# Two streams of 16 sequences, 14 steps apart, behind the attention heads, with layer norms centred and scaled on GpSimd

**Trace summary.** The page is one execution under the profiler, slowest core; times in us unless marked ns, Lnnn a source line. Parts: engine busy times, 40 slices in busy tenths (PEclk is TensorE's granted clock), DMA queues, the critical chain, the costliest instruction groups (busy, mean ns, idle before and its releaser), DMA issues.

```text
span 969.8 us, 12535 instructions
## 1 busy us (share of the span) xinstructions
PE 697.6 (72%) x3718; PEld 414.4 (43%) x3749; DVE 750.4 (77%) x1063; ACT 544.5 (56%) x1218; POOL 261.6 (27%) x282
## 2 busy tenths in 40 slices
PE   0233942899899997389999999999555140577996
PEld 0232432344344444256676666666335120423442
DVE  0225926788688888769999999999677989774898
ACT  0133813988688884278778878778432184255000
POOL 7777850000000001033535545543300103100000
PEclk9985965999999999699999999999767575697899
DMA  2232110000000000100000000000000000000000
GB/s 22 23 21 24 16 12 1 0 0 0 1 0 0 0 0 1 43 1 1 2 0 0 0 0 0 0 1 1 1 0 1 0 0 0 0 1 1 1 22 22
DMA packets 18316, 5.25 MB, mean 5 GB/s; under 512 B 16336, under 2 KB 17264, under 8 KB 18288
## 3 DMA queue, kind: packets, MB, share of 16 engines
q0 software_dynamic: 3072, 2.50, 3.0%
q1 hardware_dynamic: 15216, 2.41, 1.4%
HBM read 3.84 MB, written 1.05 MB: 5 GB/s over the span
## 4 chain that ended last, share of the span: by engine, by line
PE 54%; DVE 21%; POOL 11%; issue 8%; ACT 5%; DVEq 0%; DMA 0%; ACTq 0%; POOLq 0%
POOL R L1640 10%; PE ps L570 9%; PE ps L562 5%; PE ps L563 5%; PE ps L1516 4%; PE ps L826 4%; PE ps L805 4%; PE ps L781 3%; PE ps L846 3%; PE ps L638 2%; ACT R L939 2%; DVE xc L265 1%; PE ps L807 1%; DVE R L1460 1%; PE ps L646 1%
## 5 line engine op out<-in xcount | busy, mean ns | idle before, releaser
L526 DVE TENSOR_TENSOR R<-R 128x1024 f16<-128x1024 f32 x128 | 156.8, 1225 | 36.3 <-ACT R L497 33.8
L939 ACT ACTIVATE R<-ps,R 128x128 f32<-128x128 f32 x512 | 146.4, 381 | 13.8 <-PE ps L826 8.6
L570 PE MATMUL ps<-R,F 128*128 128x512 f16 x512 | 130.8, 379 | 2.5 <-DVE R L526 2.5
L497 ACT ACTIVATE R<-ps 128x1024 f32<-128x1024 f32 x128 | 129.4, 1022 | 0.0
L562 PE MATMUL ps<-R 128*128 128x512 f16 x256 | 97.8, 382 | 5.5 <-ACT R L497 4.4
L563 PE MATMUL ps<-R 128*128 128x512 f16 x256 | 97.6, 381 | 0.0
L1017 DVE COPY R<-ps 128x512 f32<-128x512 f32 x128 | 87.6, 685 | 7.0 <-PE ps L826 6.1
L805 PE MATMUL ps<-KZ,qs 128*128 128x512 f32 x256 | 91.7, 440 | 1.3 <-ACT R L939 1.1
L1007 DVE TENSOR_REDUCE R<-ps 128x4 f32<-128x512 f32 x128 | 87.2, 682 | 5.9 <-PE ps L807 3.7
L826 PE MATMUL ps<-ident,R 128*128 128x128 f32 x512 | 77.6, 274 | 9.2 <-DVE R L1017 7.2
L495 ACT ACTIVATE R<-ps 128x1024 f16<-128x1024 f32 x64 | 65.5, 1023 | 29.4 <-PE ps L563 29.0
(11 more groups left out here) (330 smaller groups left out, 1486.8 us busy)
## 6 DMA issues: line engine op xcount, KB each, us to landing
R<-L_tok_fourier_table_dram,idx POOLq DMA_INDIRECT x32, 3.2
R<-in_L_ffn_wq_dram SPq DMA_DIRECT2D x32, 1.0 KB
R<-n_L_tok_visit_table_dram,idx POOLq DMA_INDIRECT x32, 3.0
R<-in_L_tok_emb_table_dram,idx POOLq DMA_INDIRECT x32, 3.2
F<-in_L_ffn_Wd_dram SPq DMA_DIRECT2D x2, 256.0 KB
out_dram<-h SPq DMA_DIRECT2D x1, 512.0 KB, 3.3
R<-in_L_ffn_fc_w_dram SPq DMA_DIRECT2D x16, 1.0 KB
cols<-in_L_ffn_fc_b_dram SPq DMA_DIRECT2D x16, 0.1 KB
```

The lines of the kernel that those rows point to most:

```text
L497: act.activation(e32[:, u, :].rearrange("p (b n) -> p b n", b=2), s_in, ACT.Exp, scale=1.0 / FSCALE ** 2, accum_out=racc[:, bass.ds(it * ( ...
L526: dve.tensor_tensor(el[:, u, :], e32[:, u, :], eh[:, u, :], ALU.subtract)\
L570: pe.matmul(ps[:, 2 * slot + c, :], F4[:, bass.ds(j, 1), C:3 * C].rearrange("p t c -> p (t c)"), part[:, u, c * BANK:(c + 1) * BANK], star ...
L939: last = act.activation(Pb[:, e, g * P:(g + 1) * P], ps[:, e, g * P:(g + 1) * P], ACT.Exp, bias=negmax[:, e, g:g + 1])
```

**Starting point.**

| what | value |
|---|---|
| time, median of 3 runs | 976.44 us (971.56 to 976.79) |
| the profiled execution: its time, its span | 971.56 us, 969.8 us |
| TensorE matmul busy | 697.6 us, 72% |
| VectorE busy | 750.4 us, 77% |
| ScalarE busy | 544.5 us, 56% |
| GpSimd busy | 261.6 us, 27% |
| mean granted TensorE clock | 0.88 |

**Task.**

```python
h = h + ffn0(layernorm(h))            # end of block 0; what lies behind its attention heads:
    hn = layernorm(mixed + resid, ln_g, ln_b)             # per head, 16 wide
    fx = f_n.reshape(b, s, nh, d);  pm = fx == 0
    hx = relu(where(pm, 0.0, fx @ fc1_w.T + fc1_b))
    hx = where(pm, 0.0, hx @ fc2_w.T + fc2_b)
    hx = layernorm(hx + fx, fnorm_g, fnorm_b);  fout = hx.reshape(b, s, h)
    fg = softmax(fout @ fgate_w.T)
    return fout.reshape(b, s, nh, d) * fg[..., None]
h = h + attn1(layernorm(h))           # x = layernorm(h), 64 wide
    y = ln(x, g1, b1);  k, v, sr = y @ Wk, y @ Wv, sigmoid(y @ Wr)
    per step of a sequence: no = max(o, u + k); A, E = exp(o - no), exp(u + k - no)
        out = (A * p + E * v) / (A * q + E)
        no2 = max(w + o, k); p, q, o = A2 * p + E2 * v, A2 * q + E2, no2
    x = x + sr * out @ Wo;  h2 = ln(x, g2, b2)
    x = x + sigmoid(h2 @ Wr_ffn) * (square(relu(h2 @ Wk_ffn)) @ Wv_ffn)
h = h + ffn1(layernorm(h))            # 8 experts, top 1
    H = gelu(xf @ W1 + b1);  probs = softmax(H @ Wg + bg);  assign = argmax(probs)
    out = sum over e of where(assign == e, probs[:, e] * (H @ Wd[e] + bd[e]), 0)
```

**Modification.** Behind the heads, the 32 sequences are split into two streams of 16. Each engine's program for a stream is a generator that is cut into steps. A weaver emits step d of stream 0 and then step d - 14 of stream 1, on every engine. All instructions work on one stream's half or on one of its two quarters, and each stream has four PSUM banks of its own. GpSimd now centres four of the five norms and scales four that VectorE scaled, and also takes the gain and bias of the second norm, its gating and residual addition, three products of the recurrence and the squares of half of the hidden units. VectorE keeps the sums, the roots' refinement, the scans and the last stage. In the last stage the weighted results are written with the expert index innermost, and the sum then reads them in order. The output is stored in five parts instead of four. Squares and roots of a norm are emitted by separate steps, and the explicit early activation with the root function is gone.

```diff
+    NS = 2;  QS = NQ // NS;  TS = NT // NS;  LAG = 14         # NQ = 4 quarters, NT = 32 sequences
+    STORES = [(0, GT), (GT, NP), (NP, NP + GT), (NP + GT, NT - 2), (NT - 2, NT)]
...
+        def weave(stream):
+            going = [stream(s) for s in range(NS)]
+            ended = [False] * NS
+            d = 0
+            while not all(ended):
+                for s in range(NS):
+                    if d >= s * LAG and not ended[s]:
+                        ended[s] = next(going[s], True) is True
+                d += 1
...
+        def centred(eng, q, x, mean, w):
+            xcv = xc[:, tq(q), :].rearrange("p t (n d) -> p (t n) d", d=w)
+            eng.tensor_tensor(xcv, x, bc(mean, w), ALU.subtract).then_inc(sem(f"centred{q // QS}"), 1)
+        def normed(eng, q, dst, rstd, w, done):
...
+            eng.tensor_tensor(dstv, xcv, bc(rstd, w), ALU.mult).then_inc(told(done, q // QS), 1)
...
+        def stream_act(act, s):        # one yield ends a step; every engine has its own such stream
+            squares(act, "mix", s)
+            yield
+            roots(act, "mix", s, sd)
+            yield
+            yield
+            for q in own:
+                turned_act(act, "fx", q, even(q), xT, col(LN_G), col(LN_B))
+            yield
...
+        def stream_dve(dve, ch, s):
+            if s == 0:
+                dve.wait_ge(sem("mixing"), NT // 4 * 5 + 1)
+            ch(dve.tensor_reduce(sd[:, 0, :], by_head(fn[:, ts, :]), AX.X, ALU.add))
+            means(dve, s, sd, D)
+            yield
+            variances(dve, ch, "mix", s, sd, D, FFN_EPS)
+            yield
+            rstds(dve, ch, "mix", s, sd)
+            yield
...
-                dve.tensor_tensor(y.rearrange("p (e c) -> p e c", e=EX),
-                                  ps[:, t % 4, :].rearrange("p (e c) -> p e c", e=EX), bc(coef[:, t, :], C), ALU.mult)\
+                y = expert_sums(s, t)          # R2[:, c0:c0 + BANK].rearrange("p (c e) -> p c e", e=EX)
+                dve.tensor_tensor(y, ps[:, y_bank(s, t), :].rearrange("p (e c) -> p c e", e=EX),
+                                  row(coef[:, t, :], C), ALU.mult).then_inc(sem("y_weighted"), 1)
...
-                ch(dve.tensor_reduce(xp[:, t, :], y.rearrange("p (e c) -> p c e", e=EX), AX.X, ALU.add))
+                ch(dve.tensor_reduce(xp[:, t, :], y, AX.X, ALU.add))
...
+        def stream_pool(pool, ch, s):
+            for q in qs:
+                pool.wait_ge(sem(f"mean{s}"), norm_no("mix"))
+                centred(pool, q, by_head(fn[:, tq(q), :]), stD[:, 1, gq(q)], D)
...
+            pool.wait_ge(sem(f"rstd{s}"), norm_no("mix"))
+            for q in qs:
+                normed(pool, q, xc, stD[:, 2, gq(q)], D, "fx_ready")
...
+            for q in qs:
+                ch(pool.tensor_tensor(by_head(xc[:, tq(q), :]), by_head(fn[:, tq(q), :]), bc(fg[:, gq(q)], D), ALU.mult))
+                pool.tensor_tensor(h[:, tq(q), :], h[:, tq(q), :], xc[:, tq(q), :], ALU.add).then_inc(told("h2_ready", s), 1)
...
+            pool.tensor_tensor(seq(EV)[:, sb, 1:], seq(E2)[:, sb, 1:], seq(vT)[:, sb, 0:P - 1], ALU.mult)\
...
+            pool.tensor_tensor(P_prev[:, cs], P_prev[:, cs], srT[:, cs], ALU.mult).then_inc(told("num_gated", s), 1)
...
+            def square(k, name):
...
+                    pool.tensor_tensor(dst, dst, dst, ALU.mult).then_inc(told(f"kk_pool_{name}", s), 1)
...
-            recurrent_act(act)
-            experts_act(act)
+            weave(lambda s: stream_act(act, s))
```

More of the change, by code:

```diff
@@ L246, in scaled, with layer_norm_stats @@
                 dve.tensor_tensor(dst[:, half, :], x[:, half, :], bc(r[:, half], w), ALU.mult).then_inc(sem(name), 1)
[L248 to L263, removed]
+        def layer_norm_stats(dve, ch, x, s):
+            ch(dve.tensor_reduce(s[:, 0, :], x, AX.X, ALU.add))
+            ch(dve.tensor_scalar(s[:, 1, :], s[:, 0, :], 1.0 / C, None, ALU.mult))
+            halves = [slice(0, NP), slice(NP, NT)]
@@ L264, in layer_norm_stats @@
             for half in halves:
-                dve.tensor_tensor(xcv[:, half, :], x[:, half, :], bc(s[:, 1, half], w), ALU.subtract)\
+                dve.tensor_tensor(xc[:, half, :], x[:, half, :], bc(s[:, 1, half], C), ALU.subtract)\
                     .then_inc(sem("ln_centred"), 1)
             for i, half in enumerate(halves):
-                dve.wait_ge(sem("ln_squared"), nth_half(name, i))
-                last = dve.tensor_reduce(s[:, 3, half], sqv[:, half, :], AX.X, ALU.add)
-                ch(last)
@@ L1056, in heads_dve @@
             mix(dve, last)
[L1057 to L1123, removed]
@@ new lines, in tiles, with columns, tq, cq @@
+        def tiles(s):
+            return slice(s * TS, (s + 1) * TS)
+        def columns(s):
+            return slice(s * TP // NS, (s + 1) * TP // NS)
+        def tq(q):
+            return slice(q * GT, (q + 1) * GT)
+        def cq(q):
+            return slice(q * BANK, (q + 1) * BANK)
+        def gq(q):
+            return slice(q * GT * NH, (q + 1) * GT * NH)
+        def by_head(x):
+            return x.rearrange("p t (n d) -> p (t n) d", d=D)
+        def even(q):
+            return q // QS * 2 * QS + q % QS
@@ new lines, in odd, with odds, odds_of, per_tile @@
+        def odd(q):
+            return even(q) + QS
+        def odds(s):
+            return ps[:, odd(s * QS):odd(s * QS) + QS, :]
+        def odds_of(x, s):
+            return x[:, tiles(s), :].rearrange("p (k t) e -> p k t e", k=QS)
+        def per_tile(v, s, n):
+            return v[:, tiles(s)].rearrange("p (k t) -> p k t", k=QS).unsqueeze(3).broadcast_to((P, QS, GT, n))
+        def y_bank(s, t):
+            return even(s * QS) + t % (2 * QS)
+        def expert_sums(s, t):
+            z = t % (2 * QS)
+            c0 = (2 + z // QS) * TP + (s * QS + z % QS) * BANK
+            return R2[:, c0:c0 + BANK].rearrange("p (c e) -> p c e", e=EX)
@@ new lines, in told, with before @@
+        def told(name, s):
+            return sem(f"{[e for e, table in SIGNALS.items() if name in dict(table)][0]}{s}")
+        def before(name):
+            table = [table for table in SIGNALS.values() if name in dict(table)][0]
+            return sum(n for _, n in table[:[x for x, _ in table].index(name)])
+        def centred(eng, q, x, mean, w):
+            xcv = xc[:, tq(q), :].rearrange("p t (n d) -> p (t n) d", d=w)
+            eng.tensor_tensor(xcv, x, bc(mean, w), ALU.subtract).then_inc(sem(f"centred{q // QS}"), 1)
@@ new lines, in rstds, with squares, roots @@
+        def rstds(dve, ch, name, part, s):
+            dve.wait_ge(sem(f"var{part}"), norm_no(name))
+            dve.wait_ge(sem(f"root{part}"), norm_no(name))
+            refined_rstd(dve, ch, s, f"rstd{part}")
+        def squares(act, name, part):
+            for q in quarters(part):
+                act.wait_ge(sem(f"centred{part}"), count_of(NORMS, name, q))
+                act.activation(sq[:, tq(q), :], xc[:, tq(q), :], ACT.Square).then_inc(sem(f"squared{part}"), 1)
+        def roots(act, name, part, s):
+            act.wait_ge(sem(f"var{part}"), norm_no(name))
+            act.activation(s[:, 5, :], s[:, 4, :], ACT.Sqrt).then_inc(sem(f"root{part}"), 1)
@@ new lines, in turn, with turned_act @@
+        def turn(pe, ready, src, q, bank):
+            pe.wait_ge(told(ready, q // QS), before(ready) + q % QS + 1)
+            for p in range(4 * q, 4 * q + 4):
+                last = pe.transpose(ps[:, bank, p % 4 * P:(p % 4 + 1) * P],
+                                    src[:, 2 * p:2 * p + 2, :].rearrange("p t c -> p (t c)"), ident[:, :])
+            last.then_inc(sem(f"turned{q // QS}"), 1)
+        def turned_act(act, name, q, bank, dst, scale=None, bias=None):
+            act.wait_ge(sem(f"turned{q // QS}"), count_of(TURNS, name, q))
+            if scale is None:
+                ins = act.activation(dst[:, cq(q)], ps[:, bank, :], ACT.Copy)
+            else:
+                ins = act.activation(dst[:, cq(q)], ps[:, bank, :], ACT.Identity, scale=scale, bias=bias)
+            ins.then_inc(sem(f"turned_out{q}"), 1)
@@ new lines, in turned_dve, with turned_out @@
+        def turned_dve(dve, name, q, bank, dst, scale=None, bias=None):
+            dve.wait_ge(sem(f"turned{q // QS}"), count_of(TURNS, name, q))
+            if scale is None:
+                ins = dve.tensor_copy(dst[:, cq(q)], ps[:, bank, :])
+            else:
+                ins = dve.tensor_scalar(dst[:, cq(q)], ps[:, bank, :], scale, bias, ALU.mult, ALU.add)
+            ins.then_inc(sem(f"turned_out{q}"), 1)
+        def turned_out(eng, name, q):
+            eng.wait_ge(sem(f"turned_out{q}"), TURNS.index(name) + 1)
@@ new lines, in product, with row_products, stream_pe @@
+        def product(pe, w, src, q, bank, name):
+            pe.matmul(ps[:, bank, :], w, src[:, cq(q)], start=True, stop=True).then_inc(told(name, q // QS), 1)
+        def row_products(pe, w, k, q, name):
+            for par in range(2):
```

(238 more changed lines are left out.)

791 lines of the change are left out of this document (420 added, 371 removed).

**Predicted.** Behind the heads, serial chains mostly through VectorE were taken as the bound: 35 us stream 0 alone, 150 both streams and 48 stream 1 alone make 233 against 267 us, hence 939 us, range 912 to 965.

**Effect.** Change in run time: +1.2%.

The changed kernel takes 987.51 us (median of 4 runs, 985.31 to 989.09) against 976.5 us before: a ratio of 1.012, 95% interval 1.009 to 1.015. It is slower by about 1.2%.

The account below looks back on a forecast made before the run.

Parts of the forecast that it names:

- The step that failed: Stretch with both streams: VectorE has about 125 us to do, with 25 us of charges some 150 us.
- The ends alone: Behind the heads: stream 0 alone for 14 steps, about 35 us; stream 1 alone with routing and experts, 48 us.
- What left VectorE: Behind the heads: about 20 us of centring and scaling and 20 of products leave; 178 stay, plus 8 for split instructions.
- Collisions: Behind the heads: VectorE and GpSimd instructions stretch each other when they run side by side, charged at 15 us.
- Tables: Behind the heads: two streams exchange activation tables in turn, charged at 10 us.
- The way to the other side: GpSimd passes lock out VectorE's two-input instructions, 80 us enter the chain nearly whole, ending near 995 us; slower: 0.06.

**Why the prediction was wrong.**

The forecast was 939 us, a gain of 34 to 40; measured were 987.5 us, a loss of 11. The forecast cut the part behind the heads into three: stream 0 alone 35 us, both streams 150, stream 1 alone 48, 233 us in all. They took 40, 181 and 61, or 282 us.

**The main cause, in two parts.** First, the two streams return no more than cutting the work had cost. With the changed kernel's division of work between VectorE and GpSimd, one stream of all 32 sequences takes 982.2 us, two streams of 16 in turn 1039.6, and the two woven 14 steps apart 987.5: the cut costs 57 us and the weaving returns 52. One stream of 16 alone takes 165 us behind the heads, 0.60 of the 277 us that one stream of 32 takes. Second, GpSimd's work costs some 10 us more there than on VectorE. With all of it behind the heads put back on VectorE (with the three passes that GpSimd had before the change) and the streams kept, the kernel took 977.6 us (ratio 1.0034 to before, against 1.012). The expected gain is missing for the first reason; the loss is mostly the second.

**The step that failed** is that for the middle: "Between them VectorE has about 125 us to do; with the 25 us of charges the stretch is some 150" (the charges are 15 us for collisions and 10 for tables). The work was well sized: VectorE is busy 133.7 us there with its collisions. What failed is to take VectorE's work as the length of the stretch. VectorE was idle 47 of the 181 us. What the two streams do in that stretch takes 125 us (743.4 to 868.2) and 111 us (868.2 to 979.3) when they run in turn; woven it takes 181, so about half of the shorter one is hidden.

One reason is seen in the trace. Each engine takes both streams' steps in one fixed order, so a step that is ready waits behind the other stream's. In the timeline of the changed kernel, near its end, the root of stream 1's last norm is ready at 932.2 us:

```profile
932.01 0.21 ACT L1187 ACTIVATE st<-st 128x16 f32<-128x16 f32 x1 [0.23 <-DVE st L1172]
932.61 0.69 DVE L1754 TENSOR_REDUCE R<-R 128x64 f32<-128x512 f32 x1
933.33 0.69 DVE L1751 TENSOR_TENSOR R<-ps,coef 128x512 f32<-128x512 f32 x1
934.06 0.69 DVE L1754 TENSOR_REDUCE R<-R 128x64 f32<-128x512 f32 x1
934.78 0.69 DVE L1757 TENSOR_TENSOR h<-h,R 128x512 f32<-128x512 f32 x1
935.39 0.24 DVE L221 RECIPROCAL st<-st 128x16 f32<-128x16 f32 x1
```

VectorE first ends two of stream 0's tiles and starts on the root at 935.39, 3.2 us late, while TensorE waits for the result. How much of the whole shortfall is such waiting was not settled. A lag of 10 steps gives more shared steps, and yet took 990.2 us; so more of them do not help by themselves, and which steps meet seems to matter, though only one other lag was tried. With stream 1's steps put first the kernel took 990.6 us, too near to decide.

A second reason, in the price of the cut, is TensorE. Behind the heads it was busy 153.9 us with one stream of 32 sequences, 170.9 with the two streams in turn and 172.8 with them woven, for the same 570 matmuls. In one stage a matmul took 0.22 us with one stream, at a granted clock of 1.00, and 0.43 with half of the sequences, at 0.57. How much of the 57 us this makes was not measured; the forecast had no term for it.

**The ends alone.** The terms "at half size about 35 us" and "about half of the last stretch, 48 us" took 40 and 61. A chain of half-size instructions keeps its fixed parts: an instruction that refines a head norm's root takes 0.30 us for all sequences and 0.23 for half, and a load of an activation table 1.28 us either way. The last stretch was also counted from 876 us, behind the last norm's centring and sums, which stream 1 still has to do.

**What left VectorE.** The forecast came to some 201 us for VectorE: 178 that stay, 8 for split instructions and 15 for collisions. That was too high rather than too low; 190.8 us were measured. The difference is about what the sums of the last stage saved, which the forecast did not count: reading in order, 32 of them took 0.69 us instead of 1.03, 11 us less. But the moved passes were treated as gone from the chain. They are links of it: with one stream, gain, bias, gating and residual run in a row on GpSimd for 20 us, and VectorE waits for them. With one stream VectorE had 179 us to do instead of 219, and yet the kernel took 982.2 us, 8 more than before. The saving in work became waits: with the two streams VectorE's idle time behind the heads rose from 48 to 91 us, and was 49 us with everything back on VectorE.

**Collisions** were well sized: 15 us were charged, and VectorE's instructions took 17.3 us more than the same ones with GpSimd idle. Three groups make 6.6 us of it (a scan 3.65 us instead of 2.29, a masked product 1.18 instead of 0.69, a product 2.21 instead of 1.23). Moving only the norms back gave 984.1 us, and only the other products 982.1 us, so moving one group alone does not undo the loss.

**Tables.** The forecast charged 10 us for activation tables. With the functions replaced by ones that need none the kernel took 983.1 us: 1 to 4 us, so this term was too large.

**The way to the other side** that the prediction named, GpSimd's passes going into the chain and ending near 995 us, fits the loss, at about half its price: 10 us. That the streams would return nothing by themselves was not among the ways considered.

**What to carry to other kernels.**

Cutting a serial chain in two costs before overlap earns: measure one half alone (here 165 us, where the whole took 277) before counting on overlap, and look for the engine that sets the pace in each stage. One engine's total is a lower bound of a woven stretch and not its length. Work moved to a slower engine did not help here where it stayed a link of the chain: it turned busy time into waiting time.

**What the runs showed of the hardware.**

VectorE instructions of 16 elements that take 0.17 us alone took 0.97 us each beside GpSimd's passes, four in a row: about one GpSimd pass (1.02 us) each. This held for products of two tensors and for a TENSOR_SCALAR with one; sums were not stretched (683 ns for 512 elements in the changed kernel, 679 ns with GpSimd idle). Scans were stretched too: 4.47 us for 1024 elements in the kernel with the streams in turn, 2.29 us with GpSimd idle. GpSimd waits as well: two of its passes took 4.02 us beside a scan of VectorE, and 2.04 without one. The Trainium skill says in "Trainium Architecture — The Big Picture", section "What this means for kernel authors", that VectorE and GpSimd share a port pair under an exclusive lock, not a shared bandwidth; the stretched instructions agree with that. In "GPSIMD Engine Reference", section "1. Specifications", it names VectorE instructions with two inputs in SBUF or in a two-port mode as those that contend; the sums that kept their 0.68 us agree. The TENSOR_SCALAR has one input, and no run here shows in which mode it ran.
